# Counting the second pair's first third ahead of the first sums, and a signal per pair for gathered edges

**Trace summary.** The page is one execution under the profiler, slowest core; times in us unless marked ns, Lnnn a source line. Parts: engine busy times, 40 slices in busy tenths (PEclk is TensorE's granted clock), DMA queues, the critical chain, the costliest instruction groups (busy, mean ns, idle before and its releaser), DMA issues.

```text
span 907.9 us, 25465 instructions
## 1 busy us (share of the span) xinstructions
PE 860.8 (95%) x11341; PEld 708.5 (78%) x11341; DVE 677.1 (75%) x666; ACT 508.1 (56%) x701; POOL 399.9 (44%) x282
## 2 busy tenths in 40 slices
PE   0589999999999999899999999999999999999998
PEld 0269999999999999677877777777778867777776
DVE  7889999999999994584654555664565676787785
ACT  2767666666765564464554555454545565555544
POOL 5788888887633000405553245500010144444542
PEclk9989999999999999999999999999999999999999
DMA  3025434543444334415434434434433567788874
GB/s 113 19 84 158 137 122 146 158 142 114 136 151 149 109 112 146 150 61 149 121 104 127 121 118 122 141 103 122 122 100 85 149 193 224 232 241 243 231 221 113
DMA packets 81856, 126.85 MB, mean 140 GB/s; under 512 B 10160, under 2 KB 58544, under 8 KB 81616
## 3 DMA queue, kind: packets, MB, share of 16 engines
q1 hardware_dynamic: 78608, 121.98, 44.8%
q0 software_dynamic: 3136, 3.22, 1.6%
HBM read 84.22 MB, written 40.94 MB: 138 GB/s over the span
## 4 chain that ended last, share of the span: by engine, by line
PE 54%; DVE 3%; ACT 1%; issue 1%; DVEq 0%; ACTq 0%
PE net_ps_hi L1408 15%; PE net_ps_lo L1408 15%; PE net_ps_lo L1428 7%; PE net_ps_hi L1428 7%; PE net_ps_mt L1353 5%; PE net_ps_ft L1353 2%; PE net_ps_check L1446 1%; DVE hT L1005 1%; DVE net_first L1017 1%; ACT net_wide L1225 1%; PE net_ps_mt L1458 1%; DVE hT L1010 1%; DVE net_wide L893 0%; PE net_ps_mt L1498 0%; DVE net_stats L1059 0%
## 5 line engine op out<-in xcount | busy, mean ns | idle before, releaser
L1408 PE MATMUL net_ps_hi<-net_wide,net_first 128*128 128x512 f32 (+2 forms) x637 | 246.7, 390 | 0.0
L1408 PE MATMUL net_ps_lo<-net_wide,net_first 128*128 128x512 f32 (+2 forms) x637 | 238.8, 378 | 0.0
L1225 ACT ACTIVATE net_wide<-net_raw 128x3584 fp32r<-128x3584 uint8 (+2 forms) x64 | 193.5, 3024 | 76.3 <-PE net_ps_lo L1408 46.8
L893 DVE CAST net_wide<-net_raw 128x3584 fp32r<-128x3584 uint8 (+2 forms) x90 | 203.0, 2264 | 38.5 <-PE net_ps_lo L1428 13.3
L338 DVE TENSOR_TENSOR build_hot_lo<-build_grid_lo,build_keys_t 128x4096 bf16<-128x4096 bf16 x98 | 222.8, 2296 | 5.1 <-PE build_ps_cnt L611 5.1
L632 PE MATMUL build_ps_out<-build_parts_pad,build_cnts 128*128 128x195 bf16 x2401 | 221.1, 250 | 3.7 <-ACT build_cnts L485 2.4
L485 ACT ACTIVATE build_cnts<-build_ps_cnt 128x980 uint16<-128x980 f32 (+2 forms) x173 | 151.6, 910 | 106.7 <-PE build_ps_cnt L611 106.7
L632 PEld LDWEIGHTS build_ps_out<-build_parts_pad,build_cnts 128*128 128x128 fp8e4 x2401 | 202.6, 98 | 7.9 <-ACT build_cnts L485 3.1
L1408 PEld LDWEIGHTS net_ps_hi<-net_wide,net_first 128*128 128x128 f32 x637 | 119.7, 188 | 28.0 <-issue 7.5
L1408 PEld LDWEIGHTS net_ps_lo<-net_wide,net_first 128*128 128x128 f32 x637 | 119.9, 188 | 23.0 <-issue 2.6
L267 POOL DMA_INDIRECT edges<-in_edges,build_start_i x49 | 111.8, 2281 | 48.5 <-DVE build_start_i L333 37.8
(11 more groups left out here) (200 smaller groups left out, 749.9 us busy)
## 6 DMA issues: line engine op xcount, KB each, us to landing
net_raw<-edge_counts SPq DMA_DIRECT2D x154, 448.0 KB, 3.6
edge_counts<-build_cnts SPq DMA_DIRECT2D x168, 224.0 KB
net_raw<-edge_counts SPq DMA_DIRECT2D x14, 336.0 KB, 3.4
net_raw<-edge_counts SPq DMA_DIRECT2D x14, 224.0 KB, 2.7
xres<-in_x SPq DMA_DIRECT2D x1, 1568.0 KB, 6.7
out<-xres SPq DMA_DIRECT2D x11, 128.0 KB, 4.4
build_rows<-in_dst_rows,build_row_i POOLq DMA_INDIRECT x49
edges<-in_edges,build_start_i POOLq DMA_INDIRECT x49, 4.7
```

Of the source, the lines that this page charges most:

```text
L893: return issue(expanded[e % WIDE_RING][:, 0:n, :, :].rearrange("p w a d -> p (w a d)"), raw[e % RAW_RING][:, 0:n, :, :].rearrange("p w a d ...
L1225: expand(act, lambda to, x: nc.scalar.activation(to, x, ACT.Identity), e).then_inc(grown["act"], 1)
L1408: last = nc.tensor.matmul(ps[(b + 1) % 2][:, 0:n * P], first[:, c, lo:lo + H], expanded[e % WIDE_RING][:, 0:n, k, :], start=(c == 0), stop ...
```

**Timings so far.**

- time, median of 3 runs: 909.32 us (909.0 to 910.1)
- the profiled execution: 909.75 us, span 907.9 us
- TensorE matmul busy: 860.8 us (95%)
- VectorE busy: 677.1 us (75%)
- ScalarE busy: 508.1 us (56%)
- GpSimd busy: 399.9 us (44%)
- VectorE, 66 to 306 us: busy 237.10 of 240.00 us
- TensorE, 66 to 306 us: busy 237.11 of 240.00 us
- granted TensorE clock, mean: 0.995

**Task.**

```python
edge_index = jnp.stack([src, dst])
h = jnp.maximum(_layernorm(x, axis=-1), 0.0)
x = x + _L0_gnn_ref(h, edge_index, ...)     # two GIN layers
h = jnp.maximum(_layernorm(x, axis=-1), 0.0)
x = x + _L1_gnn_ref(h, edge_index, ...)     # message MLP, segment_sum, update MLP
...
def _gin_conv(x, src, dst, Wa, ba, Wb, bb):
    agg = jax.ops.segment_sum(x[src], dst, num_segments=N)
    h = x + agg
    h = jax.nn.relu(h @ Wa + ba)
    return h @ Wb + bb
```

**Patch.** In `use` and `count`'s loop, for pair 1 TensorE now counts each third first and then does a third of pair 0's sums, as for all other pairs. The signal that edges have arrived was one for each group of windows (pair 0; pairs 1 and 2; 3 and 4; ...). Now pairs 0 to 6 have one each, and the pairs behind them share one by twos. ScalarE's `take_bytes` waits for the signal of its pair.

```diff
--- before.py
+++ after.py
@@ -53,6 +53,7 @@
 BLOCKS = len(BLOCK_AT) - 1
 FIRST_PAIR = [lo // 2 for lo, hi in SPANS]
 SINGLY = 6
+APART = 7
 assert 4 * 512 <= NW * (P - FX) and NW <= 49 and 2 * P * NU < FAR and NW % PIECE == 0 and NW % 4 == 1 and NW % 2
 
 
@@ -78,9 +79,14 @@
         return self.ctx.__exit__(*error)
 
 
-def group_of(u):
-
-    return max(g for g, first in enumerate(FIRST_PAIR) if first <= u)
+def arrival_of(u):
+
+    return u if u < APART else APART + (u - APART) // 2
+
+
+def pairs_of(a):
+
+    return [u for u in range(NU) if arrival_of(u) == a]
 
 
 def steps(u):
@@ -196,7 +202,7 @@
         compared = ph.sem("rows_compared")
         halves_ready = ph.sem("halves_ready")
         starts_known = ph.sem("starts_known")
-        edges_in = [ph.sem(f"edges_in{g}") for g in range(len(SPANS))]
+        edges_in = [ph.sem(f"edges_in{i}") for i in range(arrival_of(NU - 1) + 1)]
         keyed = ph.sem("keyed")
         keys_copied = ph.sem("keys_copied")
         hot_ready = ph.sem("hot_ready")
@@ -261,31 +267,31 @@
                                                      bass.IndirectOffsetOnAxis(ap=row_i[:, w:w + 1], axis=0)
                                                      ).then_inc(rows_in[g % 2], 16)
 
-                def gather_edges(g, lo, hi):
+                def gather_edges(lo, hi):
                     for w in range(lo, hi):
                         pool.wait_ge(starts_known, starts_before(w) + 1)
                         nc.gpsimd.indirect_dma_start(edges[:, w, :, :].rearrange("p e k -> p (e k)"), None, a["edges"],
                                                      bass.IndirectOffsetOnAxis(ap=start_i[:, w:w + 1], axis=0)
-                                                     ).then_inc(edges_in[g], 16)
+                                                     ).then_inc(edges_in[arrival_of(w // 2)], 16)
 
                 pool.wait_ge(rows_known, 1)
                 gather_rows(0, *SPANS[0])
                 gather_rows(1, SPANS[1][0], SPANS[1][1] - 1)
-                gather_edges(0, *SPANS[0])
+                gather_edges(*SPANS[0])
                 gather_rows(1, SPANS[1][1] - 1, SPANS[1][1])
                 gather_rows(2, *SPANS[2])
-                gather_edges(1, *SPANS[1])
+                gather_edges(*SPANS[1])
                 gather_rows(3, *SPANS[3])
                 pool.wait_ge(tags, 3)
                 for t in range(2):
                     nc.gpsimd.tensor_scalar(parts66[:, :, t, 0:FT:F + 1], tag_parts[:, t, :, None].broadcast_to([P, NW, 2]), 1 / SMALLEST,
                                             None, ALU.mult).then_inc(tags, 1)
                 for g in range(2, SINGLY):
-                    gather_edges(g, *SPANS[g])
+                    gather_edges(*SPANS[g])
                     gather_rows(g + 2, *SPANS[g + 2])
                 for g in range(SINGLY, len(SPANS)):
                     for w in range(*SPANS[g]):
-                        gather_edges(g, w, w + 1)
+                        gather_edges(w, w + 1)
                         if g + 2 < len(SPANS):
                             gather_rows(g + 2, w + 2 * STEP, w + 2 * STEP + 1)
 
@@ -438,10 +444,10 @@
             def _(act):
                 def take_bytes(u):
 
-                    g = group_of(u)
+                    come = arrival_of(u)
                     to = key_bytes[:, u % BYTE_RING, :, :].rearrange("p k (w e) -> p k w e", e=RUN)
                     source = edges[:, 2 * u:2 * u + both(u), :, :].bitcast(U8).broadcast_to([P, 2, RUN, 4])
-                    act.wait_ge(edges_in[g], 16 * (SPANS[g][1] - SPANS[g][0]))
+                    act.wait_ge(edges_in[come], 16 * sum(both(v) for v in pairs_of(come)))
                     nc.scalar.activation(to[:, 0, :, :], source[:, :, :, 0], ACT.Identity, scale=1 / 64)
                     nc.scalar.activation(to[:, 1, :, :], source[:, :, :, 1], ACT.Identity, scale=-4.0)
                     nc.scalar.activation(to[:, 2, :, :], source[:, :, :, 0], ACT.Sign, bias=cut[:, 0:1])
@@ -689,12 +695,9 @@
                 for u in range(1, NU):
                     for i, (lo, hi) in enumerate(TURNS if u < NU - 1 else LAST_TURNS):
                         third = 2 * (NW + 1) * i // len(TURNS), 2 * (NW + 1) * (i + 1) // len(TURNS)
-                        if u == 1:
-                            use(0, *third)
                         for k in range(lo, hi):
                             count(u, k)
-                        if u > 1:
-                            use(u - 1, *third)
+                        use(u - 1, *third)
                 use(NU - 1, 0, both(NU - 1) * (NW + 1))
```

**After the run.** Run time stayed within half a per cent, down by 0.33%.

The changed kernel took 907.4 us (median of 7 runs, 906.27 to 908.77); the kernel before, run beside it, 910.1 us (median of 7, 909.0 to 912.94). The ratio is 0.9967 with a 95% interval of 0.9951 to 0.9982: about 3.0 us faster, between 1.6 and 4.5 us (the two medians differ by 2.7). The profiled execution took 906.27 us with a span of 904.5 us (before: 909.75 and 907.9).

The account below looks back on a forecast made before the run. TensorE and VectorE were taken as balanced, so TensorE's start set the time: 1.24 + 0.96 = 2.2 us of gaps, 0.5 us from slow sums and a few tenths sum to 3.0 us saved, 906.3 us, range 904.5 to 908.2.

Parts of the forecast that it names:

- Both gaps of TensorE: TensorE's opening: idle 1.24 us before the first sums and 0.96 us before the fourth pair's keys closes, 2.2 us.
- VectorE's 5.1 us of waiting: From 55 to 300 us VectorE waits three times for TensorE's counts; nearly all 5.1 us expected to go.
- That is not the gain: Build: VectorE's 5.1 us not counted as gain; both engines balanced at 12.75 us a pair, TensorE's own start counts.
- TensorE's start: TensorE's opening: 2.2 us from idle time, 0.5 us from slow sums, perhaps a few tenths more; 3.0 us in all.
- the slow first sums: TensorE's opening: first 33 sum matmuls took 4.41 us against 2.96 later; 0.5 us of the difference estimated to return.
- No later wait for edges: Build after the opening: no later wait for edges is shown, so the other pairs' own signals should be worth nothing.
- The way to slower: Opening: first sums begin some 0.7 us later, a wait for ScalarE's copies replaces the gaps: 910.0 us; slower, chance 0.03.

**Why the prediction was right, and where it was not.**

The change moved the first three counts of the second pair ahead of the first pair's sums on TensorE, and gave early pairs their own signals for gathered edges. I predicted 906.3 us (904.5 to 908.2), 3.0 us saved; measured were 907.4 us and a ratio of 0.9967, 3.0 us saved. The time was right, but in part by luck: one step of the way to it was wrong, a size was too small and a new wait was missing, and these errors nearly cancelled.

Main cause of the measured gain: VectorE, which paces the build, lost all three of its waits for TensorE's counts (5.1 us) and ran 5.62 us ahead; 2.04 us of that went to a new wait for compared rows near 113 us, and 3.58 us reached the start of the later layers (366.81 us against 370.39). Of the 5.62 us, 0.27 were there before the change could act, from a shorter opening in that execution. In seven of the eight executions that were traced, of all variants, the later layers begin 27.31 to 27.37 us after VectorE begins its last `hot_a` tile (370.39 and 343.02 us before, 366.81 and 339.47 changed); in the eighth, where GpSimd's gathers ran late in the opening and TensorE was still catching up at the end, 27.98 us. With the new wait removed by gathering those rows earlier, the kernel took 905.42 us beside 907.43 us for the changed one, and the later layers began 1.94 us earlier.

The rows on which the account of the two paces rests are these. VectorE's timeline in the kernel before, and TensorE's in the changed kernel, where it catches up:

```profile
86.22 3.48 DVE L338 TENSOR_TENSOR build_hot_a<-build_grid_a,build_keys_t 128x6400 f16<-128x6400 bf16 x1
...
98.97 3.49 DVE L338 TENSOR_TENSOR build_hot_a<-build_grid_a,build_keys_t 128x6400 f16<-128x6400 bf16 x1
```

```profile
120.33 1.67 PE L617 MATMUL build_ps_cnt<-build_hot_a,build_hot_lo 64*128 64x49 bf16 x120
...
132.99 1.68 PE L617 MATMUL build_ps_cnt<-build_hot_a,build_hot_lo 64*128 64x49 bf16 x120
```

- Both gaps of TensorE (1.24 us ahead of the first sums, 0.96 us ahead of the keys) close: right. The sums begin 0.38 us later (56.69 against 56.31 us), which costs nothing, as the counts were done before them.
- All of VectorE's 5.1 us of waiting goes: right.
- "That is not the gain", since the engines are balanced and TensorE's own start counts: this step failed. The two are nearly balanced, but over most of the build VectorE needs 12.88 us for a pair (111.78 to 124.66) and TensorE, where it has to catch up, 12.66 (120.33 to 132.99, behind the new wait). I read a TensorE without marked idle time as a TensorE that is full. It was held a little in each pair: the pair of 12.75 us that I read as its own work was VectorE's pace (its tiles of those pairs begin at 86.22 and 98.97 us). With one of VectorE's 98 `hot_lo` tiles made twice, 2.3 us of work, the later layers began 2.98 us later in the trace (0.53 us of it a longer wait for rows in that execution) and the median rose by 1.5 us; with the order alone changed TensorE was 2.35 us late at its second pair (76.07 against 73.72) and only 0.55 us late at the end of the build.
- TensorE's start gained 4.2 us (the second pair's sums begin at 69.51 us against 73.72), not 3.0: I gave 0.5 us to the slow first sums and they returned 1.43 (33 matmuls in 4.41 us before, 2.98 after); another 0.23 us is the earlier opening of that execution (first counts at 53.87 us against 54.10). Before, TensorE stood still for 1.24 us up to 56.31 us and the granted clock from 56 to 58 us was 0.50, the lower of its two levels (1.2 GHz); after, it went on from the counts to the sums and the clock stayed at 1.00 (2.4 GHz). The matmul rows alone showed the slowness, but not that the clock was its cause; the granted clock of those 2 us would have. Busy time by stretch (us, then busy us and instructions of TensorE, its weight loads, VectorE, ScalarE and GpSimd, then granted clock, DMA share, GB/s), before and then in the changed kernel:

```profile
56.00:58.00 2.00, 1.69 (x11) 1.55 (x12) 2.00 (x1) 0.25 (x1) 1.70 (x2) 0.50 0.28 79
```

```profile
56.00:58.00 2.00, 1.96 (x60) 1.88 (x57) 2.00 (x1) 2.00 (x6) 1.70 (x2) 1.00 0.45 133
```

- "No later wait for edges": right, but I looked at the waits for edges only. The rows of `dst` come from the same GpSimd queue, and an engine that runs 5.6 us earlier asks for them 5.6 us earlier. That wait was not in my sum, and its 2.0 us offset most of what the wrong step had left out: 5.6 - 2.0 = 3.6, where I had 3.0. That the two came so close is the lucky part.
- The two parts were summed as if each had its share. They don't add up: the order alone gave nothing (911.71 us, ratio 1.0009), as TensorE then waited 5.05 us for the fourth pair's keys; the signals alone brought the later layers forward by 1.23 us (908.62 us, ratio 0.9975), 0.54 us of it a shorter opening. The order uses what the signal frees. How much the signals give alone is not settled: their median lies 2.4 us below that of the kernel before (1.1 to 3.5). The signals of the other early pairs were not tried by themselves.
- The way to slower (another wait takes the place of the gaps): no such wait came up on TensorE in the opening; it came up on VectorE, five pairs later, and took 2.0 of 5.6 us.

**What to carry to other kernels.**

Two engines that both show 99% busy are not both the limit: compare the time of one round in a stretch where one of them is behind and catches up, since that is its own pace. When a change lets the pacing engine start earlier, list everything that it consumes and how far ahead each producer is; the gain ends at the first producer with less slack than the gain, here an engine that issued one transfer after another with 0.30 us between them. Two changes, one that removes a wait and one that moves work into the room ahead of it, can be worth more together than one by one: here one of them alone gave nothing.

**What the runs showed of the hardware.**

GpSimd's gathers take half the time when VectorE stands idle, against when it makes its one-hot tiles without a break. Timeline of GpSimd, the kernel before, where VectorE stands idle from 64.3 to 66.99 us and from 69.28 to 71.19 us:

```profile
62.66 2.48 POOL L260 DMA_INDIRECT build_rows<-in_dst_rows,build_row_i  x1 [0.30 <-issue]
65.44 0.95 POOL L260 DMA_INDIRECT build_rows<-in_dst_rows,build_row_i  x1 [0.30 <-issue]
66.70 0.95 POOL L260 DMA_INDIRECT build_rows<-in_dst_rows,build_row_i  x1 [0.30 <-issue]
67.96 2.15 POOL L267 DMA_INDIRECT edges<-in_edges,build_start_i  x1 [0.30 <-issue]
70.42 0.95 POOL L267 DMA_INDIRECT edges<-in_edges,build_start_i  x1 [0.30 <-issue]
```

The changed kernel, where VectorE makes four tiles without a break (8.88 us from 58.97 us) and then one of 3.48 us:

```profile
62.38 1.90 POOL L266 DMA_INDIRECT build_rows<-in_dst_rows,build_row_i  x1 [0.30 <-issue]
...
66.78 1.90 POOL L266 DMA_INDIRECT build_rows<-in_dst_rows,build_row_i  x1 [0.30 <-issue]
68.98 3.10 POOL L273 DMA_INDIRECT edges<-in_edges,build_start_i  x1 [0.30 <-issue]
```

Each of these ends 0.9 us after VectorE goes from one tile to the next (a tile begins at 67.78 us, the gather ends at 68.68; the next begins at 71.18, the gather ends at 72.08), as if the 0.95 us of work could begin only there. It is not every VectorE instruction that does this: in the opening of the kernel before, gathers beside VectorE's reductions, which have one input, take 0.94 us (timelines of VectorE and of GpSimd):

```profile
18.81 3.59 DVE L375 TENSOR_REDUCE build_stats<-build_cnts 128x12 f32<-128x768 f32 x4
```

```profile
20.01 0.94 POOL L267 DMA_INDIRECT edges<-in_edges,build_start_i  x1 [0.31 <-issue]
```

The Trainium skill, "SBUF — State Buffer", section "SBUF: two separate sides", says that a VectorE instruction with two inputs in SBUF and a GpSimd instruction that reads SBUF want the same pair of ports, and that the one that starts first holds it for the whole instruction while the other is blocked. VectorE's tiles have two inputs in SBUF (the grid and the keys), and a gather reads its row numbers there; the trace agrees as far as GpSimd is held, 1.90 and 3.10 us against 0.95. The Trainium skill, "DMA: Bandwidth & Descriptors", section "SWDGE vs HWDGE vs iDMA", adds that GpSimd writes the descriptors of its transfers into SBUF; whether the gathers were held at that or at reading the row numbers, no run here shows. In the other direction the measurement differs: a tile of VectorE that began at 66.99 us, 0.29 us into a gather of 0.95 us, took 2.29 us like the others, and beside gathers of 1.90 us its tiles take 2.28 to 2.29 too.

This has to do with the change. With VectorE's idle time gone, GpSimd needed 50.3 us (60.18 to 110.46 us) for the gathers up to the rows of window 25, where it had needed 47.2 (60.46 to 107.68). The rows that VectorE wanted 5.6 us earlier came 2.8 us later. How the 2.0 us of the new wait divide between the two was not tried.
